# Expert slots of mixed size (two blocks and one block), and a result phase that loads the activations' high part once for both weight parts

### What does this kernel compute?

```python
B, S, SE, D, H, FF, E, K = (2, 512, 512, 256, 16, 1024, 8, 2)

def _moe(x, rw, rb, w1, b1, w2, b2):
    T = x.shape[0] * x.shape[1]
    xf = x.reshape(T, D)
    router_weights = jax.nn.softmax(xf @ rw + rb, axis=-1)
    topw, topi = jax.lax.top_k(router_weights, K)
    topw = jax.nn.softmax(topw, axis=-1)
    combine = jnp.zeros((T, E), xf.dtype).at[jnp.arange(T)[:, None], topi].add(topw)
    h = jax.nn.gelu(jnp.einsum('td,edf->etf', xf, w1) + b1[:, None, :], approximate=False)
    eo = jnp.einsum('etf,efd->etd', h, w2) + b2[:, None, :]
    out = jnp.einsum('etd,te->td', eo, combine)
    return out.reshape(x.shape)

x = _layernorm(x + _attn(x, x, x, ..., True), ln1_g, ln1_b)
x = _layernorm(x + _attn(x, encoder_output, encoder_output, ..., False), ln2_g, ln2_b)
x = _layernorm(x + _moe(x, router_w, router_b, e_w1, e_b1, e_w2, e_b2), ln3_g, ln3_b)
...
x = x + _mha(x, x, sa_wq, sa_wk, sa_wv, sa_wo)
x = x + _swiglu(x, samlp_wg, samlp_wu, samlp_wd)
x = x + _mha(x, y, ca_wq, ca_wk, ca_wv, ca_wo)
x = x + _swiglu(x, camlp_wg, camlp_wu, camlp_wd)
```

### Which lines change?

A slot is now of two blocks of 128 rows (8 slots) or of one (7 slots), 23 blocks in all instead of 30; in order of execution slot 0 and the odd slots are of two blocks, the others of one. The routing computes for each expert how many full pairs of blocks and whether a single block it needs, and the row of each token from that; the rows of the tokens are made before the slots' experts. In the result phase one load of the hidden activations' high part goes with one matmul of 512 columns, the high and the low part of the second weights side by side, and the low part of the activations with one of 256; VectorE adds the two halves while it takes the result out. The high part of the second weights is made by GpSimd instead of ScalarE, the ids are scattered after the first two slots' tokens have come in, and SyncE asks for a slot's ids one slot later.

```diff
@@ -28,10 +28,29 @@
 NEG = -1.0e30
 EPS = 1e-5
 TOP = 2
-SLOT = 256
-
-SLOTS = (TOP * T + E * (SLOT - 1)) // SLOT
-ST = SLOT // P
+BLOCKS = (TOP * T + E * (P - 1)) // P
+LARGE = TOP * T // (2 * P)
+SMALL = BLOCKS - 2 * LARGE
+SLOTS = LARGE + SMALL
+ROWS = BLOCKS * P
+CASES = T // (2 * P)
+
+SLOT_NO = (0,) + tuple(n for i in range(SMALL) for n in (i + 1, LARGE + i))
+
+
+def blocks_of(s):
+
+    return 2 if SLOT_NO[s] < LARGE else 1
+
+
+def first_block(s):
+
+    return 2 * SLOT_NO[s] if SLOT_NO[s] < LARGE else LARGE + SLOT_NO[s]
+
+
+def rows_of(s):
+
+    return slice(first_block(s) * P, (first_block(s) + blocks_of(s)) * P)
...
@@ -876,10 +910,11 @@
                 def slot_turn(s):
                     pair = take_a(("xs", s))
                     pe.wait_ge(*slot_in[s % 2].when(s))
-                    for t in range(ST):
+                    w = blocks_of(s) * P
+                    for t in range(blocks_of(s)):
                         for c in range(DC):
-                            mm = pe.transpose(pair[:, c * SLOT + t * P:c * SLOT + (t + 1) * P],
-                                              xS[s % 2][:, t, c * P:(c + 1) * P], ident[:, :])
+                            mm = pe.transpose(pair[:, c * w + t * P:c * w + (t + 1) * P],
+                                              slot_in_rows(s)[:, t, c * P:(c + 1) * P], ident[:, :])
                     mm.then_inc(*a_full.next(("xs", s)))
 
                 def slot_hidden(s):
@@ -889,20 +924,28 @@
                     for f in range(FC):
                         bank = take_b(("h", s, f))
                         for i, (c, (m, n)) in enumerate(((c, p) for c in range(DC) for p in PASSES)):
-                            mm = pe.matmul(bank[:, 0:SLOT], w[m][:, c, f * P:(f + 1) * P],
-                                           slot_x(s % 2, n)[:, c, :], start=(i == 0), stop=(i == 3 * DC - 1))
+                            mm = pe.matmul(bank[:, 0:blocks_of(s) * P], w[m][:, c, f * P:(f + 1) * P],
+                                           slot_x(s, n)[:, c, :], start=(i == 0), stop=(i == 3 * DC - 1))
                         mm.then_inc(*b_full.next(("h", s, f)))
 
                 def slot_result(s):
                     pair = take_a(("eo", s))
                     pe.wait_ge(*vec.when(("w2", s)))
-                    w = [w2_part(s % 2, part).rearrange("p (c n) -> p c n", c=FC) for part in range(2)]
-                    for t in range(ST):
-                        for i, (f, (m, n)) in enumerate(((f, p) for f in range(FC) for p in PASSES)):
-                            if t == 0 and i % (3 * PIECE) == 0:
+                    at = 4096 + 2048 * (s % 2)
+                    both = arena_r[:, 0:16384].rearrange("p (i x) -> p i x", i=2)[:, :, at:at + 2048]\
+                        .rearrange("p i (c n) -> p c i n", c=FC)
+                    high = 1
+                    for t in range(blocks_of(s)):
+                        out = pair[:, 2 * t * D:2 * (t + 1) * D]
+                        for f in range(FC):
+                            if t == 0 and f % PIECE == 0:
                                 pe.wait_ge(*vec.when(("h", s, f // PIECE)))
-                            mm = pe.matmul(pair[:, t * D:(t + 1) * D], slot_hid(s % 2, m)[:, f, t * P:(t + 1) * P],
-                                           w[n][:, f, :], start=(i == 0), stop=(i == 3 * FC - 1))
+                            hid = [slot_hid(s, part)[:, f, t * P:(t + 1) * P] for part in range(2)]
+                            if f:
+                                pe.matmul(out[:, D:2 * D], hid[1], both[:, f, high], start=False, stop=False)
+                            mm = pe.matmul(out, hid[0], both[:, f], start=(f == 0), stop=(f == FC - 1))
+                            if not f:
+                                pe.matmul(out[:, D:2 * D], hid[1], both[:, f, high], start=False, stop=False)
                     mm.then_inc(*a_full.next(("eo", s)))
 
                 def ranks():
@@ -1270,40 +1313,55 @@
                 dve.wait_ge(*a_free.now())
                 dve.wait_ge(*vec.now())
 
-                need = ends[:, 0, 4:4 + E]
-                link(dve.tensor_scalar(need, rank[:, NT, :], 0.0, None, ALU.is_gt))
-                for k in range(1, T // SLOT):
-                    link(dve.scalar_tensor_tensor(out=need, in0=rank[:, NT, :], scalar=float(k * SLOT), in1=need,
-                                                  op0=ALU.is_gt, op1=ALU.add))
+                count = rank[:, NT, :].unsqueeze(1).unsqueeze(3).to_broadcast([P, 2, E, CASES])
+                link(dve.tensor_tensor(above[:, :, :, :], count, case_no[:, :, :].unsqueeze(2).to_broadcast([P, 2, E, CASES]),
+                                       ALU.is_gt))
+                link(dve.tensor_reduce(ends[:, 0, :, 4:4 + E], above[:, :, :, :], AX.X, ALU.add))
+                link(dve.tensor_tensor(ends[:, 0, 0, 4:4 + E], ends[:, 0, 0, 4:4 + E], ends[:, 0, 1, 4:4 + E], ALU.subtract))
                 for i, by in enumerate((1, 2, 4)):
-                    link(dve.tensor_tensor(ends[:, i + 1, 4:4 + E], ends[:, i, 4:4 + E],
-                                           ends[:, i, 4 - by:4 - by + E], ALU.add))
-
-                link(dve.tensor_tensor(past[:, :, :], ends[0:1, 3, 4:4 + E].unsqueeze(1).to_broadcast([1, SLOTS, E]),
-                                       slot_no[:, :].unsqueeze(2).to_broadcast([1, SLOTS, E]), ALU.is_le))
+                    link(dve.tensor_tensor(ends[:, i + 1, :, 4:4 + E], ends[:, i, :, 4:4 + E],
+                                           ends[:, i, :, 4 - by:4 - by + E], ALU.add))
+                singles, pairs = ends[:, 3, 0, :], ends[:, 3, 1, :]
+                link(dve.tensor_scalar(pair_row[:, :], pairs, float(2 * P), None, ALU.mult))
+                link(dve.tensor_tensor(rank[:, 0:NT, :], rank[:, 0:NT, :],
+                                       pair_row[:, 3:3 + E].unsqueeze(1).to_broadcast([P, NT, E]), ALU.add))
+                link(dve.tensor_scalar(base[:, :], pairs[:, 3 + E:4 + E], 2.0, float(2 * LARGE), ALU.mult, ALU.max))
+                link(dve.tensor_scalar(single_row[:, :], singles[:, 3:3 + E], base[:, 0:1], None, ALU.add))
+                link(dve.tensor_scalar(moved[:, :], single_row[:, :], float(BLOCKS), float(2 * LARGE - 2 - BLOCKS),
+                                       ALU.is_ge, ALU.mult))
+                link(dve.tensor_tensor(single_row[:, :], single_row[:, :], moved[:, :], ALU.add))
+                link(dve.scalar_tensor_tensor(out=single_row[:, :], in0=single_row[:, :], scalar=float(P),
+                                              in1=pair_row[:, 4:4 + E], op0=ALU.mult, op1=ALU.subtract))
+                link(dve.tensor_tensor(place[:, :, :], rank[:, 0:NT, :],
+                                       pair_row[:, 4:4 + E].unsqueeze(1).to_broadcast([P, NT, E]), ALU.is_ge))
+                link(dve.tensor_tensor(place[:, :, :], place[:, :, :],
+                                       single_row[:, :].unsqueeze(1).to_broadcast([P, NT, E]), ALU.mult))
+                link(dve.tensor_tensor(rank[:, 0:NT, :], rank[:, 0:NT, :], place[:, :, :], ALU.add))
+                link(dve.tensor_tensor(chosen[:, :, :, :], chosen[:, :, :, :],
+                                       rank[:, 0:NT, :].unsqueeze(1).to_broadcast([P, TOP, NT, E]), ALU.mult))
+                link(dve.tensor_reduce(placed[:, :, :], chosen[:, :, :, :], AX.X, ALU.add))
+                dve.tensor_copy(place_no[:, :, :], placed[:, :, :]).then_inc(*vec.next("places"))
+                dve.tensor_scalar(end_of[:, 0:E], pairs[0:1, 4:4 + E], 2.0, None, ALU.mult).then_inc(*vec.next())
+                link(dve.tensor_scalar(end_of[:, E:2 * E], singles[0:1, 4:4 + E], base[0:1, 0:1], None, ALU.add))
+                link(dve.tensor_tensor(past[:, :, :], end_of[:, :].unsqueeze(1).to_broadcast([1, SLOTS, 2 * E]),
+                                       slot_no[:, :].unsqueeze(2).to_broadcast([1, SLOTS, 2 * E]), ALU.is_le))
                 link(dve.tensor_reduce(slot_ef[:, :], past[:, :, :], AX.X, ALU.add))
+                link(dve.tensor_scalar(wrapped[:, :], slot_ef[:, LARGE:SLOTS], float(E), -float(E), ALU.is_ge, ALU.mult))
+                link(dve.tensor_tensor(slot_ef[:, LARGE:SLOTS], slot_ef[:, LARGE:SLOTS], wrapped[:, :], ALU.add))
                 link(dve.tensor_scalar(slot_ef[:, :], slot_ef[:, :], float(E - 1), None, ALU.min))
                 dve.tensor_copy(slot_e[:, :], slot_ef[:, :]).then_inc(*vec.next("slot_e"))
-                dve.wait_ge(*vec.now())
-
-                link(dve.scalar_tensor_tensor(out=rank[:, 0:NT, :], in0=ends[:, 3, 3:3 + E].unsqueeze(1).to_broadcast([P, NT, E]),
-                                              scalar=float(SLOT), in1=rank[:, 0:NT, :], op0=ALU.mult, op1=ALU.add))
-                for k in range(TOP):
-                    link(dve.tensor_tensor(place[:, :, :], chosen[:, k], rank[:, 0:NT, :], ALU.mult))
```

(120 more changed lines are left out.)

12 lines of the change are left out of this document (6 added, 6 removed).

### Where does the old version spend its time?

The page is one execution under the profiler, slowest core; times in us unless marked ns, Lnnn a source line. Parts: engine busy times, 40 slices in busy tenths (PEclk is TensorE's granted clock), DMA queues, the critical chain, the costliest instruction groups (busy, mean ns, idle before and its releaser), DMA issues. The chain is left out here.

```text
span 1068.8 us, 15315 instructions
## 1 busy us (share of the span) xinstructions
PE 958.6 (90%) x5718; PEld 620.8 (58%) x5718; DVE 662.3 (62%) x1021; ACT 538.6 (50%) x982; POOL 149.0 (14%) x126
## 2 busy tenths in 40 slices
PE   8999999999998747599999995899799989998997
PEld 4555544333333333499999982555478655544686
DVE  5667789888886254376777635555473387745733
ACT  3455446777778602388887824243252323333521
POOL 9100300020000106502111213000020300000200
PEclk9999999999999968699999997799899989989899
DMA  8434304010210017467676530030000370200001
GB/s 277 144 124 121 74 33 140 21 52 21 92 31 21 1 40 272 112 234 238 211 235 208 185 104 0 1 119 2 1 1 1 79 158 1 106 14 0 1 1 40
DMA packets 72020, 93.89 MB, mean 88 GB/s; under 512 B 20483, under 2 KB 49419, under 8 KB 71659
## 3 DMA queue, kind: packets, MB, share of 16 engines
q1 hardware_dynamic: 68587, 86.87, 26.5%
q0 software_dynamic: 2720, 6.04, 1.6%
q10 hardware_dynamic: 640, 0.00, 0.0%
HBM read 65.88 MB, written 17.33 MB: 78 GB/s over the span
## 5 line engine op out<-in xcount | busy, mean ns | idle before, releaser
L1104 DVE TENSOR_REDUCE negmax<-a_bank 128x2 f32<-128x1024 f32 (+2 forms) x240 | 260.9, 1114 | 44.0 <-PE a_bank L750 23.5
L1519 ACT ACTIVATE probs<-b_bank 128x512 f32<-128x512 f32 (+1 forms) x302 | 163.4, 589 | 128.0 <-PE b_bank L781 68.3
L792 PE MATMUL b_bank<-arena_r 64*128 64x512 f32 (+3 forms) x384 | 85.4, 443 | 17.9 <-ACT probs L1519 11.6
L820 PE MATMUL o_bank<-probs,vx 128*32 128x512 f32 (+3 forms) x548 | 100.4, 577 | 1.1 <-ACT probs L1519 1.1
L892 PE MATMUL b_bank<-parts_r,arena_r 128*128 128x256 f32 x720 | 89.1, 283 | 2.3 <-ACT probs L1577 2.3
L904 PE MATMUL a_bank<-arena_r 128*128 128x256 f32 x720 | 89.7, 285 | 0.0
L892 PEld LDWEIGHTS b_bank<-parts_r,arena_r 128*128 128x128 f32 x720 | 87.2, 191 | 2.7 <-ACT probs L1577 2.7
L904 PEld LDWEIGHTS a_bank<-arena_r 128*128 128x128 f32 x720 | 87.2, 192 | 0.0
L792 PEld LDWEIGHTS b_bank<-arena_r 64*128 64x128 f32 x384 | 37.6, 185 | 84.6 <-ACT probs L1519 49.8
L738 PE MATMUL a_bank<-arena_r 64*128 64x512 f32 (+3 forms) x384 | 81.8, 435 | 3.7 <-DVE negmax L1104 1.9
L1308 DVE TENSOR_TENSOR arena_r<-arena,arena_r 128x2048 fp32r<-128x2048 f32 x30 | 67.6, 2289 | 16.2 <-ACT arena_r L1568 16.2
(11 more groups left out here) (207 smaller groups left out, 1524.2 us busy)
## 6 DMA issues: line engine op xcount, KB each, us to landing
arena<-in_L_xattn_e_w SPq DMA_DIRECT2D x30, 1024.0 KB, 5.5
arena_r<-parts_r SPq DMA_DIRECT2D x42, 256.0 KB
arena_r<-scratch_kr SPq DMA_DIRECT2D x24, 256.0 KB, 10.2
scratch_kr<-parts_r SPq DMA_DIRECT2D x8, 512.0 KB
sent<-in_ctx SPq DMA_DIRECT2D x15, 256.0 KB, 3.3
oT<-sent SPq DMA_DIRECT2D x15, 256.0 KB, 5.2
arena_r<-scratch_k SPq DMA_DIRECT2D x12, 256.0 KB, 5.0
arena<-in_ctx SPq DMA_DIRECT2D x2, 1024.0 KB, 7.7
```

The costliest lines, as they stand in the source:

```text
L792: mm = pe.matmul(banks[e][:, i * w:(i + 1) * w], k, q, start=True, stop=not a.causal, skip_group_check=i > 0)
L820: mm = pe.matmul(o_bank[at:at + w, q0:S], v_head(a, v_tile(a, b, kt), g * a.G + j), p, start=(kt == 0), stop=(kt == a.KT - 1), tile_positi ...
L1104: dve.tensor_reduce(negmax[:, gi % 2, half, qt, j:j + a.per_job], scores, AX.X, ALU.max, negate=True).then_inc(*a_free.next(step))
L1519: act.activation(prob_bufs[n % ring][:, 0:w], b_slot(key)[:, 0:w], ACT.Exp, scale=a.scale)\
```

### How long did it take before?

| | before |
|---|---|
| median of 3 runs | 1068.32 us (1066.97 to 1071.98) |
| profiled execution, its own time | 1070.55 us |
| span of the profile | 1068.8 us, granted clock 0.943 |
| TensorE matmul busy | 958.6 us (90%) |
| TensorE weight load busy | 620.8 us (58%) |
| VectorE busy | 662.3 us (62%) |
| ScalarE busy | 538.6 us (50%) |
| GpSimd busy | 149.0 us (14%) |
| hidden phase (L892), result phase (L904) | 720 matmuls each, 89.1 and 89.7 us |

### Faster or slower?

Slower: a run takes 4.0% more time than it did.

| | before | after |
|---|---|---|
| median | 1069.38 us (4 runs) | 1113.11 us (4 runs, 1107.89 to 1115.4) |
| ratio | | 1.0402, 95% interval 1.0356 to 1.0447 |
| profiled execution, its own time | 1070.55 us | 1112.32 us |
| span, granted clock | 1068.8 us, 0.943 | 1110.5 us, 0.913 |
| first hidden phase starts | 444.96 us | 446.67 us |

The kernel became 4% slower. The stage that the change was to shorten is 47.2 us longer; of the rest of the span, 5.5 us came back elsewhere: the time behind the stage's last result phase was 435.5 us instead of 442.7, in code that the change doesn't touch.

A forecast was written before the change was run, and what follows sets the result against it. TensorE was taken as the limit, with the weights' chain between hidden phases limiting the gain. Gains of 13 us (pairs), 3 (short last result) and 2 (token loads), less 1 (routing) and 3 (rest), gave 14: 1054 us, range 1037 to 1069.

The forecast's parts named there:

- The sum for a pair of slots: Expert stage, a full and a one-block slot: 22.2 us instead of 24, 13 us saved over 7 pairs.
- TensorE waits about 3 us behind a full hidden phase: Expert stage: only 3.1 us of half-slot work covers the first weights' copy and subtraction, so TensorE waits about 3 us.
- a share of 3 us put down for all small things together: Whole kernel: later id scatters, denser DMA and idle TensorE together cost perhaps 3 us.
- 48 hidden matmuls of 128 columns take about 4.2 us: One-block slot's hidden phase: about 34 ns less per matmul than with 256 columns, so 4.2 us instead of 5.8.
- mixed slots are worth 35 us to TensorE alone: Expert stage, by TensorE alone: a full and a half slot take 19 us instead of 24, 35 us over 7 pairs.
- a stream of short matmuls behaves like one of long ones: One-block hidden phase: not stated outright; 48 matmuls of 128 columns were priced at 4.2 us from score-line times.
- The result phase takes 5.5 us instead of 6.0: Full slots' result phase: same columns, a third fewer loads, about 5.5 us instead of 6.0.
- The chain from hidden phase to hidden phase takes 6.1 us: Between hidden phases: last GELU, ScalarE's part of x, 1.9 us weight copy, 2.3 us subtraction; 6.1 us in the pair's sum.
- The strongest other side: Expert stage: GpSimd's copy costs up to 4.7 us, VectorE stalls every slot, clock falls in gaps; 1078 us; slower 0.11.
- Token loads ahead of the id scatters save 2 us, the later ids and the rest cost 3: Token loads ahead of id scatters add about 2 us gain; later id scatters, denser DMA, idle TensorE cost perhaps 3.

### Why was the prediction wrong?

I forecast 1054 us; the kernel takes 1113.11 us, 4% slower than before. The main cause is TensorE's clock. Ahead of each one-block slot's hidden phase TensorE now idles for about 3.8 us, the granted clock falls from 1.00 to 0.50, and the 48 matmuls of 128 columns that follow run at 0.50: 10.3 to 10.5 us in six of seven phases, where the one that met no idle time took 5.47. The turn and the first result matmuls behind them run at 0.50 too, for 2.9 us. With useless matmuls in the gap and every wait left as it was, the clock stayed at 1.00, a pair of slots took 24.2 us instead of 30.5, the stage of all slots 198.3 us instead of 228.4, and the kernel 1080.89 us: about 30 of the 44 us lost.

The sum for a pair of slots, a full one and a one-block one, was 5.8 + 6.1 + 4.2 + 6.1 = 22.2 us: full hidden phase, chain to the next one, one-block hidden phase, turn and full result phase. The trace has 5.66 + 7.01 + 10.30 + 7.57 = 30.54. The step that failed is the price of the last two terms: both were priced at the full clock behind a new idle time, and the one-block hidden phase at too little even for that clock.

Point by point:

- **"TensorE waits about 3 us behind a full hidden phase."** Right in place and nearly in size: 3.8 us, on VectorE's subtraction of the first weights, which has the same 128x2048 elements for one block as for two. What failed is that I priced the wait at its own length, and a lower clock only as a share of 3 us put down for all small things together. The wait cost 3.8 us and then about 6 us more in each pair (30.5 against 24.2 us).
- **"48 hidden matmuls of 128 columns take about 4.2 us."** Wrong at either clock: 5.47 us at 1.00 (114 ns each) against 5.82 for 256 columns (121 ns), and 10.5 us at 0.50 (219 ns). The price was the difference of two busy times (4.4 and 5.5 us for 32), read from a line that alternates with another one and works on 64 partitions; the same row has 137 ns for a matmul of 128 columns, not the 87 that I used. With it fell the claim that mixed slots are worth 35 us to TensorE alone. The Trainium skill, "TensorE: Matmul & The Clock Gate", section "LDWEIGHTS (loading the stationary operand)", gives columns / 1.2 ns; from that, 107 ns is the estimate for the 128 columns of these loads. Spacings of 114 and 121 ns for 128 and 256 moving columns agree with loads that set the pace, though no run here changed the load by itself. The Trainium skill's section "Back-to-back issue gap" on that page gives about 81 ns for 128 moving columns, from which the phase is estimated at 3.9 us; the trace doesn't agree, and it decides.
- **That a stream of short matmuls behaves like one of long ones.** With the one-block slot's hidden matmuls made 256 columns wide (half of them unused), the same 4 us of idle dropped the clock, but it was back at 1.00 inside the phase, which took 8.4 us; the kernel took 1092.69 us, 20 us less for twice the columns. So the gap alone costs 2.6 us in a phase (8.4 against 5.82), and the 128-column stream behind it makes that 5.0 (10.5 against 5.47) and carries the low clock on into the result phase. At 1.00 the 128-column stream kept the clock wherever nothing idled ahead of it.
- **"The result phase takes 5.5 us instead of 6.0."** Wrong in size, though right in direction: a third fewer loads brought 0.15 us, 5.69 instead of 5.83 us from its start to the next hidden phase, in the changed kernel at the full clock as well as alone. The 6.0 us was the phase's busy time, whose modelled end runs into the next phase. With only the joint result phase put into the kernel before, the stage took 180.0 us instead of 181.2. The median was 6.6 us lower (1063.87 us, ratio 0.9952, 0.9923 to 0.9981), but most of the difference between the profiled executions lies behind the stage, in unchanged code.
- **"The chain from hidden phase to hidden phase takes 6.1 us."** It was read where TensorE's own work filled the same time. Where TensorE did wait for it, it took 5.8 us with the second weights' high part on ScalarE, and 7.0 us in the changed kernel, since VectorE's subtractions are slower beside GpSimd's copy.
- **The strongest other side: GpSimd's weight copy, and the clock falling in the gaps, 1078 us.** It named the mechanism but mis-sized both parts. The copy takes 1.9 us, not 4.7, and VectorE's subtractions beside it take 1.2 us longer in all. With that copy on ScalarE again the gap was 2.6 us, the clock fell within the first 2 us or so of the phase, a pair took 27.7 us and the kernel 1097.06 us. So moving that copy to GpSimd costs 16 us here, by 1.2 us of gap in each pair, by the clock for most of the rest, and perhaps by the id scatters that stood behind it.
- **"Token loads ahead of the id scatters save 2 us, the later ids and the rest cost 3."** The saving hardly showed: from the load of the later attention's first weights (at 382.43 and 384.57 us) to the first hidden phase it was 62.5 us before and 62.1 after, with the longer routing in it. The cost was much too small. With the gap kept busy, putting the id scatters back first shortened the stage from 198.3 to 183.3 us. But the first tokens then landed so late that it began at 462.5 instead of 443.3 us, and with 5 us more behind the stage the kernel was 7 us slower (1088.3 against 1080.89; 1.0195 against 1.0117 of the kernel before). The kernel before, with its ids first as well, had no such late start, so the order alone doesn't explain it.

What the 23 blocks instead of 30 are worth with the clock at 1.00: the changed kernel with a busy gap, ids first and the weight copy on ScalarE had a stage of 175.4 us, against 180.0 us with 256-row slots and the same result phase. That is 4.6 us, with 2.8 us of filling in each pair. The weights, not the rows, set the time of a one-block slot: without filling, and with the same copy on ScalarE, TensorE waited 2.6 us for them in each pair. The first tokens of that kernel came late, so its whole time was 1079.15 us.

Left open: why the clock stays at 0.50 under the 128-column stream (the runs show that it does, not what in the stream decides it), why the first tokens land late in the changed kernel with its ids first and not in the kernel before, and whether an order exists in which neither the ids nor the first tokens wait.

### What carries over to other kernels?

Before halving a matmul's moving columns, find a stretch of the same operand type and the same partitions, at full clock and by itself, where the short form runs, and read its spacing from start to start; if each has a weight load of its own, half the columns may save nearly nothing (here 0.35 of 5.82 us). A stage in which TensorE was busy without a gap has a value that its busy share doesn't show: price a new idle time of a few microseconds by the granted clock of the work behind it, not by its own length. And when fixed work (here 1.9 and 2.3 us on a weight matrix) hides behind work that shrinks, compare the two at the small size first.

### What did the runs show of the hardware?

- After 3.8 to 4.0 us of idle TensorE the granted clock was 0.50; after 2.6 us, with the second weights copied by ScalarE, it fell 0.8 to 2.2 us into the next phase (an estimate from the phases' 8.5 to 9.8 us and 114 and 219 ns for a matmul). A dense stream of 128-column matmuls then stayed at 0.50 for 10.5 us. One of 256 columns was back at 1.00 within its 8.4 us, and a result phase of 512 and 256 columns, behind 6.0 us of idle, after about 5 us.
- A matmul with a 128x128 load of its own took 114 ns with 128 and 121 ns with 256 moving columns at 1.00, and 219 ns with 128 and 213 ns with 256 at 0.50. In the joint result phase one of 512 and one of 256 columns took 356 ns together at 1.00, where three of 256 took 364 ns in the kernel before.
- VectorE's two subtractions of 128x2048 took 4.49 us together, and 5.71 us where a GpSimd copy of that size (1.90 us) overlapped the first.
- With 16 id scatters, four stores of 512 KB and two weight loads of 1 MB beside them, the first token loads (256 KB) of the changed kernel took 19.7 us to land, against 7.7 us where the scatters waited; the kernel before, whose stores were issued earlier, took 10.3 us with the scatters beside. In the first of these the DMA engines were busy at a share of 1.11 from 435 to 440 us and moved 93 GB/s (length, busy of PE, PEld, DVE, ACT, POOL, clock, DMA share, GB/s):

```profile
435.00:440.00 5.00, 3.47 (x13) 2.30 (x11) 3.54 (x3) 0.00 (x0) 4.08 (x4) 0.67 1.11 93
```
